# W2 of seven experts cast to bf16 ahead of the expert stage, the last expert at the odd places, and other moves of loads

### Which function is being tuned?

```python
def reference(L0_attn_x, L0_attn_Wq, L0_attn_Wk, L0_attn_Wv, L0_attn_Wo, L0_ffn_ln_g, L0_ffn_ln_b, L0_ffn_rW, L0_ffn_rb, L0_ffn_W1, L0_ffn_b1, L0_ffn_W2, L0_ffn_b2):
    # attention: x (8, 2048, 1024), 16 heads of 64
        q = (x @ Wq).reshape(B, T, nh, hd).transpose(0, 2, 1, 3)
        ...
        attn = jnp.einsum('bhqd,bhkd->bhqk', q, k) / jnp.sqrt(jnp.float32(hd))
        attn = attn + bias[None, :, None, :]
        masked = jnp.where(causal[None, None], attn.astype(jnp.float32), jnp.finfo(jnp.float32).min)
        out = jnp.einsum('bhqk,bhkd->bhqd', jax.nn.softmax(masked, axis=-1), v)
        ...
        return out @ Wo
    # mixture of 8 experts, two for each token: W1 (8, 1024, 2048), W2 (8, 2048, 1024)
        z = _layernorm(x, ln_g, ln_b)
        logits = jnp.einsum('bth,he->bte', z, rW) + rb
        probs = jax.nn.softmax(logits, axis=-1)
        topv, topi = jax.lax.top_k(probs, TOP_K)
        mask = jnp.sum(jax.nn.one_hot(topi, E, dtype=probs.dtype) * topv[..., None], axis=-2)
        w = mask / jnp.maximum(jnp.sum(mask, axis=-1, keepdims=True), 1e-08)
        hid = jax.nn.gelu(jnp.einsum('bth,ehf->btef', z, W1) + b1, approximate=False)
        outs = jnp.einsum('btef,efh->bteh', hid, W2) + b2
        return x + jnp.sum(outs * w[..., None], axis=2)
    # the layer
    x = x + _layernorm(attention(_layernorm(x)))
    x = x + _layernorm(experts(_layernorm(x)))
    return x
```

### Which lines change?

- W2 of experts 1 to 7 is copied from float32 in DRAM to bf16 in DRAM (`w2b`) in 56 pieces of 32 rows, 1 MB of float32 each, one at every fifth step of attention from step 16; the indirect loads of W2 read `w2b`. W1 is still cast on its way in.
- The odd places take blocks 22 downward to 12, so place 1 is always of the last expert. Its weights are loaded by plain DMAs from the end of attention on, W2 and half of W1 ahead of the last table writes, the other half of W1 after the first token gathers. The tail's buffers move out of the regions those weights go to.
- A row of the routing table has 16 floats (64 bytes) for 2 before.
- Loads of x into the buffers of the output tiles are issued 8 steps earlier, those of the normalised input 2 steps earlier; SyncE no longer waits for each store to land before it goes on, and the tail's x tiles are loaded as their buffers come free.
- The router's weights are the second load of the kernel, three DRAM copies move to step 8, two lists are gathered before the first token gathers for four before, and a Gelu is run once ahead of the experts.

```diff
@@ -173,13 +173,14 @@
     cst_in = din("cst", [128, 96], F32)
     bfc_in = din("bfc", [128, 384], BF16)
     f_in = din("fac", [128, 1024], BF16)
-    tab0_in = din("tab0", [TABR, 2], F32)
+    tab0_in = din("tab0", [TABR, 16], F32)
     z0_in = din("z0", [SPARE, C], BF16)
     y_out = nc.dram_tensor("y", [T, C], F32, kind="ExternalOutput").ap()
     x1d = dscr("x1d", [T, C], F32)
     accd = dscr("accd", [T + SPARE, C], F32)
     zd = dscr("zd", [T + SPARE, C], BF16)
-    tab = dscr("tab", [TABR, 2], F32)
+    tab = dscr("tab", [TABR, 16], F32)
+    w2b = dscr("w2b", [(E - 1) * 2 * 128, 8192], BF16)
     tab4 = tab.rearrange("(r two) c -> r (two c)", two=2)
 
     pl = Plan()
...
@@ -188,7 +189,7 @@
     MK = _mask_counts()
     slope = _slopes(NH)
 
-    BLK = [p // 2 + (12 if p % 2 else 0) for p in range(NPL)]
+    BLK = [22 - p // 2 if p % 2 else p // 2 for p in range(NPL)]
 
...
         tx = [xt_[0], xt_[1], xr, at_[1]]
-        tz = [vt("tz%d" % i, [128, 1024], BF16, (96 + 2 * i) * KB) for i in range(4)]
-        tzT = [vt("tzT%d" % i, [128, 1024], BF16, (104 + 2 * i) * KB) for i in range(4)]
-        tst = vt("tst", [128, 128], F32, 112 * KB)
-        trs = vt("trs", [128, 512], F32, 113 * KB)
-        tpos = vt("tpos", [128, 8], I32, 115 * KB)
-        tdat = vt("tdat", [128, 16], F32, 115 * KB + 64)
-        xsc = vt("xsc", [128, 1024], F32, 116 * KB)
+        tz = [vt("tz%d" % i, [128, 1024], BF16, (164 + 2 * i) * KB) for i in range(4)]
+        tzT = [vt("tzT%d" % i, [128, 1024], BF16, (148 + 2 * i) * KB) for i in range(4)]
+        tst = vt("tst", [128, 128], F32, 174 * KB)
+        trs = vt("trs", [128, 512], F32, 176 * KB)
+        tpos = vt("tpos", [128, 8], I32, 174 * KB + 512)
+        tdat = vt("tdat", [128, 128], F32, 174 * KB + 576)
+        xsc = vt("xsc", [128, 640], F32, 131 * KB)
 
 
         W1s = [vt("W1a", [128, 16384], BF16, 0), vt("W1b", [128, 16384], BF16, 64 * KB)]
...
 
+        def x1_stored(e):
+            for k in range(2):
+                e.wait_ge(s_x1s[k], 16 * 6)
+            e.wait_ge(s_x1t, 16 * 4)
+
+        def u_stored(e):
+            for k in range(2):
+                e.wait_ge(s_us[k], 16 * 6)
+            e.wait_ge(s_ust, 16 * 4)
+
         def off0(s):
             g, kb = STEP[s]
...
@@ -343,56 +357,61 @@
         @block.sync
         def _(e):
             e.dma_start(out=xh[0][:, :], in_=x_in[0:128, :]).then_inc(s_xh[0], 16)
+            e.dma_start(out=rwf[:, :], in_=rw_in).then_inc(s_c, 16)
             e.dma_start(out=cst[:, :], in_=cst_in).then_inc(s_c, 16)
             e.dma_start(out=bfc[:, :], in_=bfc_in).then_inc(s_c, 16)
             for t in range(1, 4):
                 e.dma_start(out=xh[t][:, :], in_=x_in[t * 128:(t + 1) * 128, :]).then_inc(s_xh[t], 16)
             e.dma_start(out=FS[:, :], in_=f_in).then_inc(s_c2, 16)
-            e.dma_start(out=rwf[:, :], in_=rw_in).then_inc(s_c2, 16)
             e.dma_start(out=xr[:, :], in_=x_in[512:640, :]).then_inc(s_x, 16)
             e.dma_start(out=b1a[:, :], in_=b1_in).then_inc(s_b1a, 16)
-            e.dma_start(out=tab, in_=tab0_in).then_inc(s_dd, 16)
-            e.dma_start(out=zd[T:T + SPARE, :], in_=z0_in).then_inc(s_dd, 16)
-            e.dma_start(out=accd[T:T + SPARE, :], in_=x_in[0:SPARE, :]).then_inc(s_dd, 16)
+
...
+            def tail_x(i):
+                e.dma_start(out=tx[i][:, :], in_=x_in[(12 + i) * 128:(13 + i) * 128, :]).then_inc(s_tx0[i], 16)
+
             for it in range(NIT + 6):
-                for t in pl.pos["lns"].get(it + 4, []) if it else \
-                        [t for k in range(5) for t in pl.pos["lns"].get(k, [])]:
+                if it == 8:
+                    e.dma_start(out=tab, in_=tab0_in).then_inc(s_dd, 16)
+                    e.dma_start(out=zd[T:T + SPARE, :], in_=z0_in).then_inc(s_dd, 16)
+                    e.dma_start(out=accd[T:T + SPARE, :], in_=x_in[0:SPARE, :]).then_inc(s_dd, 16)
+                for t in pl.pos["lns"].get(it + 6, []) if it else \
+                        [t for k in range(7) for t in pl.pos["lns"].get(k, [])]:
                     e.wait_ge(s_z1, t)
                     e.dma_start(out=xr[:, :], in_=x_in[t * 128:(t + 1) * 128, :]).then_inc(s_x, 16)
-                for o in pl.pos["sa"].get(it, []):
+                for o in pl.pos["sa"].get(it + 8, []):
                     if o >= 2:
-                        e.wait_ge(s_x1s, 16 * (o - 1))
+                        e.wait_ge(s_x1s[o % 2], 16 * (o // 2))
                         e.wait_ge(s_u, o - 1)
-                    e.dma_start(out=xt_[o % 2][:, :], in_=x_in[o * 128:(o + 1) * 128, :]).then_inc(s_x0, 16)
+                    e.dma_start(out=xt_[o % 2][:, :], in_=x_in[o * 128:(o + 1) * 128, :]).then_inc(s_x0[o % 2], 16)
                 for o in pl.pos["x1"].get(it - 1, []):
                     e.wait_ge(s_x1, o + 1)
-                    e.dma_start(out=x1d[o * 128:(o + 1) * 128, :], in_=xt_[o % 2][:, :]).then_inc(s_x1s, 16)
-                    e.wait_ge(s_x1s, 16 * (o + 1))
+                    e.dma_start(out=x1d[o * 128:(o + 1) * 128, :], in_=xt_[o % 2][:, :]).then_inc(s_x1s[o % 2], 16)
                 for o in pl.pos["z"].get(it - 1, []):
                     e.wait_ge(s_u, o + 1)
-                    e.dma_start(out=accd[o * 128:(o + 1) * 128, :], in_=at_[o % 2][:, :]).then_inc(s_us, 16)
+                    e.dma_start(out=accd[o * 128:(o + 1) * 128, :], in_=at_[o % 2][:, :]).then_inc(s_us[o % 2], 16)
                     e.wait_ge(s_z, o + 1)
                     e.dma_start(out=zd[o * 128:(o + 1) * 128, :], in_=zt[:, :]).then_inc(s_zs, 16)
-                    e.wait_ge(s_us, 16 * (o + 1))
-                    e.wait_ge(s_zs, 16 * (o + 1))
-
-            e.wait_ge(s_u, 12)
-            e.wait_ge(s_us, 16 * 12)
-            e.wait_ge(s_x1s, 16 * 12)
-            e.wait_ge(s_z, 12)
-            e.wait_ge(s_z1, 16)
-            for i in range(4):
-                e.dma_start(out=tx[i][:, :], in_=x_in[(12 + i) * 128:(13 + i) * 128, :]).then_inc(s_tx0[i], 16)
+
+                    if o == 10:
+                        e.wait_ge(s_z1, 16)
+                        tail_x(2)
+                        e.wait_ge(s_x1s[0], 16 * 6)
+                        tail_x(0)
+                    if o == 11:
+                        e.wait_ge(s_x1s[1], 16 * 6)
+                        tail_x(1)
+                        e.wait_ge(s_us[1], 16 * 6)
+                        tail_x(3)
             for i in range(4):
                 o = 12 + i
                 e.wait_ge(s_tx, i + 1)
-                e.dma_start(out=x1d[o * 128:(o + 1) * 128, :], in_=tx[i][:, :]).then_inc(s_x1s, 16)
+                e.dma_start(out=x1d[o * 128:(o + 1) * 128, :], in_=tx[i][:, :]).then_inc(s_x1t, 16)
                 e.wait_ge(s_tz_, i + 1)
                 e.dma_start(out=zd[o * 128:(o + 1) * 128, :], in_=tz[i][:, :]).then_inc(s_zs, 16)
                 e.wait_ge(s_tu, i + 1)
-                e.dma_start(out=accd[o * 128:(o + 1) * 128, :], in_=ta[i][:, :]).then_inc(s_us, 16)
-
-            e.wait_ge(s_x1s, 16 * 16)
+                e.dma_start(out=accd[o * 128:(o + 1) * 128, :], in_=ta[i][:, :]).then_inc(s_ust, 16)
+
+            x1_stored(e)
             e.wait_ge(s_m2, 16 * 22)
             for k in range(4):
...
@@ -418,7 +437,7 @@
                 e.dma_start(out=WK[:, dc * 1024:(dc + 1) * 1024], in_=wk_in[:, dc, :]).then_inc(s_wk[dc], 16)
 
             last_w = e.to_reg(E * 256 - 1)
-            last_w2 = e.to_reg(E * 256 - 1)
+            last_w2 = e.to_reg((E - 1) * 256 - 1)
             last_b2 = e.to_reg(E - 1)
             wqk(0)
             for half in range(2):
...
 
+            def end_w1(q):
+                r0 = (E - 1) * 256 + q * 128
+                e.dma_start(out=W1s[1][:, q * 8192:(q + 1) * 8192], in_=w1_in[r0:r0 + 128, :]).then_inc(s_wf[1][q], 16)
+
+            def end_w2(q):
+                r0 = (E - 1) * 256 + q * 128
+                e.dma_start(out=W2s[1][:, q * 8192:(q + 1) * 8192], in_=w2_in[r0:r0 + 128, :]).then_inc(s_wf[1][2 + q], 16)
...
+
+            ncast = 0
             for it in range(NIT + 6):
 
...
                     first_w2(3)
+                if it >= 16 and (it - 16) % 5 == 0 and ncast < 56:
+                    e.wait_ge(s_sc, 2 * it + 1)
+                    r0 = 32 * ncast
+                    e.dma_start(out=w2b[r0:r0 + 32, :], in_=w2_in[256 + r0:288 + r0, :], max_dma_last_dim=4096
+                                ).then_inc(s_cw, 16)
+                    ncast += 1
...
                                     posi[:, (o % 2) * 2 + k:(o % 2) * 2 + k + 1], 0),
-                                in_=dat[:, (o % 2) * 4 + 2 * k:(o % 2) * 4 + 2 * k + 2], in_offset=None
+                                in_=dat[:, (o % 2) * 32 + 16 * k:(o % 2) * 32 + 16 * k + 16], in_offset=None
                             ).then_inc(s_tab[o % 2], 16)
+
+            e.wait_ge(s_pv, NST)
+            end_w2(0)
+            end_w2(1)
+            end_w1(1)
             e.wait_ge(s_tps, 1)
...
```

(86 more changed lines are left out.)

### What did one profiled run look like?

How to read it: one execution, slowest core, us unless ns; L and a number is a source line. 1 busy time by engine, 2 the same in 40 slices (tenths; PEclk the granted TensorE clock), 3 DMA queues, 4 the chain that set the end, 5 groups by cost and what they waited for, 6 DMA issues and landing times.

```text
span 1571.9 us, 26293 instructions; the slowest of 8 cores (1512.7 to 1571.9 us)
## 1 busy us (share of the span) xinstructions
PE 1251.8 (80%) x8163; PEld 636.7 (41%) x8163; DVE 582.4 (37%) x1316; ACT 602.6 (38%) x1600; POOL 304.6 (19%) x289
## 2 busy tenths in 40 slices
PE   1959999788999989713879679987899789999910
PEld 0323333222332322312556446654565456656600
DVE  3365665564544635362112012202212112212128
ACT  0225655565678768521212112221131112313217
POOL 2000000100000001015222143321433053433000
PEclk9979999899999989956989889999899999999965
DMA  9910111334282644764999984999499952595597
GB/s 181 161 50 10 47 61 48 75 75 35 48 121 55 102 48 100 130 121 94 158 181 179 182 145 73 185 179 164 71 160 174 214 110 41 75 212 98 138 290 286
DMA packets 52784, 191.74 MB, mean 122 GB/s; under 512 B 16512, under 2 KB 18816, under 8 KB 47360
## 3 DMA queue, kind: packets, MB, share of 16 engines
q0 software_dynamic: 33728, 124.91, 46.9%
q1 hardware_dynamic: 18928, 65.16, 16.7%
HBM read 462.61 MB, written 55.24 MB: 329 GB/s over the span
## 4 chain that ended last, share of the span: by engine, by line
PE 62%; DMA 12%; issue 8%; DVE 7%; DVEq 4%; another core or an unknown queue 4%; ACT 2%; SPq 0%; POOL 0%; ACTq 0%; POOLq 0%
PE pb L768 20%; PE pb L781 19%; PE pb L585 6%; PE pb L641 4%; PE pb L668 4%; DMA W1a<-w,idx 3%; PE pb L594 3%; PE pb L604 2%; PE pb L673 2%; DMA x1d<-xt 2%; DMA zd<-zt 2%; DVEq L927 2%; DMA xr<-x 1%; DMA rwf<-rw 1%
## 5 line engine op out<-in xcount | busy, mean ns | idle before, releaser
L827 ACT ACTIVATE slab<-pb 128x512 bf16<-128x512 f32 (+3 forms) x896 | 315.4, 480 | 201.6 <-PE pb L641 177.1
L908 ACT ACTIVATE hT<-pb,b1p 128x256 bf16<-128x256 f32 x352 | 166.4, 473 | 569.7 <-PE pb L768 559.1
L768 PE MATMUL pb<-zTa,W1a 128*128 128x256 bf16 x1536 | 181.3, 279 | 20.1 <-DMA W1a<-w,idx 9.5
L781 PE MATMUL pb<-W2a,hT 128*128 128x512 bf16 x768 | 173.2, 387 | 14.4 <-DMA W2a<-w,idx 14.4
L768 PE MATMUL pb<-zTb,W1b 128*128 128x256 bf16 x1408 | 165.5, 279 | 17.3 <-ACT hT L908 8.0
L768 PEld LDWEIGHTS pb<-zTa,W1a 128*128 128x128 bf16 x1536 | 142.9, 99 | 59.1 <-issue 27.3
L781 PE MATMUL pb<-W2b,hT 128*128 128x512 bf16 x704 | 157.1, 384 | 11.1 <-DMA W2b<-w,idx 11.1
L668 PE MATMUL pb<-slab,VS 128*64 128x512 bf16 (+3 forms) x640 | 125.9, 378 | 34.6 <-DVE slab L1089 32.2
L768 PEld LDWEIGHTS pb<-zTb,W1b 128*128 128x128 bf16 x1408 | 130.9, 99 | 52.5 <-issue 21.9
L468 POOL DMA_INDIRECT tab<-dat,posi x24 | 24.3, 1014 | 514.3 <-DVE posi L1014 511.0
L519 POOL DMA_INDIRECT accd<-yb,toki x46 | 72.7, 1580 | 257.6 <-DMA accd<-yb,toki 176.9
(11 more groups left out here) (229 smaller groups left out, 1365.1 us busy)
## 6 DMA issues: line engine op xcount, KB each, us to landing
x1f<-x1d SPq DMA_DIRECT2D x4, 2048.0 KB, 26.7
accf<-accd SPq DMA_DIRECT2D x8, 1024.0 KB, 12.9
y<-accf SPq DMA_DIRECT2D x16, 512.0 KB, 2.8
xt<-x SPq DMA_DIRECT2D x14, 512.0 KB, 4.2
x1d<-xt SPq DMA_DIRECT2D x14, 512.0 KB
xr<-x SPq DMA_DIRECT2D x13, 512.0 KB, 4.8
accd<-at SPq DMA_DIRECT2D x12, 512.0 KB
W2a<-w POOLq DMA_DIRECT2D x4, 1024.0 KB
```

The lines of the kernel that those rows point to most:

```text
L768: r = e.matmul(PB[4 + fc % 2][:, 0:256], W1s[h][:, w0:w0 + 128], zT[h][:, cc * 256:(cc + 1) * 256], start=(cc == 0), stop=(cc == 7))
L781: r = e.matmul(PB[2 * i + hs][:, :], hT[:, fc * 256 + i * 128:fc * 256 + i * 128 + 128], W2s[h][:, fc * 1024 + hs * 512:fc * 1024 + hs * 5 ...
L827: r = e.activation(slab[it % 4][:, hp * 512 + a0:hp * 512 + a1], PB[2 * (it % 2) + hp][:, a0:a1], AF.Exp, bias=float(bias), scale=0.125)
L908: e.activation(hT[:, fc * 256:(fc + 1) * 256], PB[4 + fc % 2][:, 0:256], AF.Gelu, bias=b1[:, 16 * p + fc:16 * p + fc + 1], scale=1.0).then ...
```

### How fast was the old version?

| what | us |
|---|---|
| median of 3 runs | 1562.9 (1555.1 to 1596.3) |
| the profiled execution's own time | 1573.76 |
| span of its slowest core (core 3) | 1571.9 |
| spans of the 8 cores | 1512.7 to 1571.9 |
| PE busy in the span | 1251.8 (80%) |
| matmuls of the experts' first product start | 736 |
| matmuls of the last place end | 1501 |

### What was predicted before the run?

Bounds: TensorE with stops for weights in the experts, serial loads and stores of output tiles in attention. Experts 65, start 10, x loads 22, casts -5, gap 3: about 95 us off 1562.9, giving 1468 us, range 1425 to 1515.

### Did it help?

The edit saved 7.0% of the run time.

The changed kernel takes 1451.5 us (median of 4 runs), 0.930 of the kernel before (95% interval 0.9248 to 0.9352). The profiled execution's slowest core is core 7, with a span of 1447.6 us; the 8 cores lie between 1426.8 and 1447.6.

What follows compares the result with a forecast made beforehand.

Steps and rivals of the forecast that it cites:

- DMA demand as what stops the experts and the clock following the stops: Expert stage: DMA demand falls by about a fifth, most weight stops go, the clock follows; 65 us of the 100 lost.
- the 49 us of waits: Expert stage: TensorE's waits for DMA, 14.4 + 14.2 + 11.1 + 9.5 us, part of the 100 us above undisturbed time.
- the last expert's load out of the stage and the switches spread over it: Expert stage: load taken out and parity switches spread more evenly, counted with W2's halved bytes in the 65 us gain.
- the gap as staying near its size: Routing before the experts: fewer lists first, but 12 MB of weights ahead of the table writes; 3 us gained.
- the rival that had been named: Casts saturate memory, delaying attention; weights hold up table writes and token gathers: 80 us or more eaten, near 1590; slower 0.03.
- The casts' price: Attention: the 56 casts load the DMA engines only where these stand at 0.2 to 0.5 busy; perhaps 5 us lost.
- The earlier loads of x: Attention: x loads no longer held back by SyncE for stores; 20 to 25 us back, 22 in the sum.
- TensorE's 32.2 us of waits for the mask by VectorE: Attention: waits read as VectorE standing behind x loads that SyncE held back for stores; 20 to 25 us recoverable.
- The router's weights earlier: Start of attention: router's weights come second; worth 8 to 12 us before other loads bind, 10 in the sum.
- The wait of 25.8 us at the start: Start of attention: wait said to hang on the router's weights, which landed at 25 us; 8 to 12 us recoverable.

### Why was the prediction right, and where its steps were not?

The forecast was 1468 us, a gain of 95, mostly in the expert stage; the kernel took 1451.5, a gain of 111. The expert stage was forecast well, and its mechanism was right. That the total fell inside the range is in part luck: the longer rows of the routing table, which the forecast did not price, were worth 39 us ahead of the experts when they were put into the old kernel alone, and they covered casts and weights ahead that cost more than was forecast.

**The main cause: W2 moves in half the bytes while the experts run.** The copy alone, put into the old kernel, shortened the expert stage from 722.9 to 664.9 us on the median core; the whole change brings it to 665.2. Without the copy and with all else changed the stage took 702.9. TensorE had waited up to 8 us at a time for W1 and W2, with the DMA engines at a share of 1.0 in much of the stage; on the slowest core of the changed kernel those waits are 0.4 us in all, the granted clock is 1.00 from 800 to 1350 us, and 23 places of about 29 us run one behind the other. This step of the forecast, DMA demand as what stops the experts and the clock following the stops, was right. Its size was 65 us; it was 58 on the median core and 99 between the slowest cores of the two profiled executions. The forecast's reading of that stage was slightly off: on core 3 it ran from 734.2 to 1500.5 us, not from 736, and a wait of 4.1 us for W1 is missing from the 49 us of waits; neither moves the sum.

**The reordering was credited and did nothing.** The forecast had the last expert's load out of the stage and the switches spread over it as part of the gain. With the old order and no load ahead, the experts took 667.7 us for 665.2. Loading ahead made the step before it longer: the gap, from the start of attention's last matmuls to the experts' first, was 76.4 us with it and 64.3 without, since the writes of the routing table queued behind 12 MB of weights. The kernel without that load took 1435.3 us. The forecast took the gap as staying near its size with 3 us to gain; it shrank by 11 and would have shrunk by 23.

**The length of the table's rows was not priced at all, and the copy hangs on it.** The forecast spoke of the routing without the change from 8 to 64 bytes a row. With nothing but the long rows, the old kernel's attention ended 21 us earlier and the gap fell from 87.4 to 69.2 us (1553.6 to 1533.0 us in all, on one chip). With nothing but the copy the old kernel became slower, 1578.7 us: attention ended at 738.8 for 654.8. Rows and copy together gave 1480.8. Put back into the kernel without the weights ahead, 8-byte rows cost 79 us, 1514.2 for 1435.3. So the rival that had been named, casts that hold up attention's loads and stores, is real. Its size hangs on the rows: in the old kernel the casts cost attention 84 us beside writes of 8 bytes and 22 beside writes of 64, and the same change that brings the casts brings the long rows.

| attention ends / gap / experts, us | rows of 8 bytes | rows of 64 bytes |
|---|---|---|
| W2 read as float32 | 654.8 / 87.4 / 722.9 | 633.3 / 69.2 / 723.2 |
| W2 copied to bf16 | 738.8 / 82.8 / 664.9 | 655.5 / 69.0 / 663.9 |

**When attention gained and lost.** TensorE does 640 matmuls of the weighted values, spread over the whole of attention, so the start of the 151st or the 501st is a mark of how far a kernel has come. These are the marks in us from the core's first instruction, medians over the 8 cores:

| start of matmul | 1st | 151st | 251st | 501st | last |
|---|---|---|---|---|---|
| kernel before | 60.3 | 243.3 | 350.7 | 554.9 | 654.8 |
| with the copy alone | 61.9 | 244.3 | 375.7 | 598.8 | 738.8 |
| with the long rows alone | 61.8 | 247.7 | 342.1 | 538.6 | 633.3 |
| with rows and copy | 61.1 | 246.3 | 340.2 | 538.7 | 655.5 |
| changed kernel, SyncE's old schedule | 50.7 | 234.6 | 328.9 | 527.2 | 642.4 |
| changed kernel | 51.7 | 235.7 | 331.7 | 528.4 | 622.2 |

**The casts' price was forecast at 5 us.** In the changed kernel they cost 9: without them attention ended at 621.2 us for 622.2, but the gap was 69.4 for 76.4, so the experts began at 690.7 for 699.6. With long rows and the old, serial schedule of SyncE they cost attention 22 us, all of it after the 501st mark; with short rows as well, 84, none of it before the 151st mark at 244 us. The first table write was issued at 258 us in the old kernel (core 0), the first cast at 117 us in the old kernel with the copy.

**The earlier loads of x: size near, place wrong.** The forecast had 20 to 25 us. With the casts on, the old schedule put back ends attention 20 us later (642.4 for 622.2), and the experts begin 12.5 later, as the gap is then shorter. But the row it argued from, TensorE's 32.2 us of waits for the mask by VectorE over the whole of attention, is still 29.3 us in the changed kernel; that wait does not tell late loads from other delays of VectorE. The marks show that the old schedule costs nothing up to the 501st and everything behind it. What the changed kernel wins between the 151st and the 251st, 96 us for 107, is the rows': with the long rows alone that stretch takes 94.

**The router's weights earlier: about the size forecast.** The forecast had them, with what other loads leave of it, at 10 us. The wait of 25.8 us at the start fell to 10.9, and the changed kernel stands 8.6 us ahead at the first mark and 7.6 at the 151st. The slowest cores of the two profiled executions, held against each other, hide this: the same matmuls start at 37.97 us for 46.05, but later ones at 127.47 for 128.35. At the 151st mark core 3 of the old kernel was 4 us ahead of its median core and core 7 of the changed one 2 us behind. Against the old kernel with the long rows and the copy, and with SyncE's old schedule in both, the lead at the 151st mark is 12 us. Three DRAM copies that moved from the start to step 8, among them the one that fills the table, 1264 KB with long rows for 158, are part of this, and no run tells them from the router's weights.

How the sum came out on the median core: the experts began 42 us earlier (742.0 to 699.6), where the forecast's terms for the start, the x loads, the casts and the gap made 30, and they took 58 us less, where it had 65. Going from kernel to kernel, the start of the experts moved from 742.0 to 702.5 with the long rows, back to 725.7 with the copy, to 712.1 with the earlier start, the new order, the weights ahead and the smaller moves, and to 699.6 with SyncE's new schedule. The rest of the 111 us is the difference between the slowest core and the median one, which was larger before.

What stays open: why 8-byte writes land late. The runs show that they do, and that they cost much more when casts share the queues, but not what happens in the DMA engine. Of the 20 us by which the changed order with float32 W2 (702.9) beats the old (723.2), no run tells order from the load ahead.

The Trainium skill, "DMA: Bandwidth & Descriptors", section "Specifications", gives 512 bytes as the least transfer for full rate and says that below it the engine does a read-modify-write. Rows of 8 and of 64 bytes are both below that bound, and no run here has table rows above it. Between these two lengths the runs show a large step: GpSimd's wait for the table's last writes was 10.9 to 27.3 us with the one and 1.9 with the other.

### What carries over to other kernels?

Read what a transfer costs when it meets the rest: a part that saves 58 us in its own stage made the kernel slower when it was alone, since its copies shared the DMA engines with tiny writes and a serial chain of stores and loads; measure pairs of parts as well as single ones. Where a kernel scatters rows of 8 bytes to DRAM, try rows of 64, even if most of the row is padding. Before loading something early, look at what stands behind it in the same queue and whether the stop that it spares is still there once the other parts have gone in. And when two profiles are compared for how far they have come, take the same mark on all cores: two single cores hid a lead of 8 us here.

### What did the runs show of the hardware?

- Table writes by index of 2 floats a row left the next gather waiting 10.9 to 27.3 us after the last of 8 was issued (three kernels, all cores); with 16 floats a row it waited 1.9 us on all cores if no large load stood ahead in the queue, and behind 12 MB of weights 5.2 to 7.1 us without the casts and 4.6 to 11.8 with them.
- With 8-byte rows among the casts the DMA engines counted as busy all of the time and moved 122 GB/s; with 64-byte rows 167 GB/s.
- TensorE's granted clock, 0.91 to 0.97 while it stopped again and again for weights, is 0.99 or 1.00 of full speed (2.4 GHz) from 800 to 1350 us on each of the 8 cores of the changed kernel, with TensorE busy 542 us or more of 550 in that stretch: the lower clock in that stage came with the stops and went with them.
